# Attention layer: the second stage's first units placed between the first stage's tiles, in one program block, with the variances on ScalarE

## The edit

The first two blocks of the program become one, so that no engine waits for the others between the stages. Units 0 to 7 are put between the tiles: one each after tiles 15, 17, ... 29, all in PSUM banks 6 and 7. For this, q and k of the first blocks are fetched in the midst of the first stage, and the high parts of x lie in q tiles 3 and 4 rather than 2 and 3. The first shift is made and sent out at the last tiles. Units 8 and 9 follow the tiles, units 10 to 21 are done two to a step in the first six steps, and from there one to a step. The variances of the tiles move from a VectorE tensor_scalar to a ScalarE activation.

```diff
+EARLY = TPB
...
-        x_h = q3[2:4]
+        x_h = q3[3:5]
...
+        early_at = tuple(range(TILES - 1 - 2 * EARLY, TILES - 1, 2))
...
+            def unit(j):
+                return j // TPB, j % TPB // QUAD, j % QUAD, bank_sum if j < EARLY else bank_s1 + 2 * (j % 2)
...
+            def before(j):
+                return j - 1 if j < EARLY else j - 2 if j >= EARLY + 2 else -1
...
+            def asked(n):
+                first = EARLY + 2 + 2 * n
+                return (first, first + 1) if first < n + LEAD else (n + LEAD,) if n + LEAD < UNITS else ()
...
+            def settled(n):
+                return n - 3 if n < TPB else n
...
# SyncE, in the first stage
+                    if hb == 2:
                         for par in range(2):
                             sp.wait_ge(a_stored[par], 16 * nstores)
...
                         fetch_kv(sp, 0)
                         fetch_q(sp, 0)
+                    store(sp, hb // 2, hb % 2)
+                    if hb == 3:
                         fetch_q(sp, 1)
+                        fetch_kv(sp, 1)
+                        fetch_q(sp, 2)
+                put_shift(0)
+                store(sp, B - 1, 1)
...
# GpSimd
                 for t in range(TILES):
+                    if t == TILES - 2:
+                        new_shift(0)
+                    if t == TILES - 1:
+                        low_shift(0)
                     rotate(t)
...
# VectorE
-                variance(0)
...
-                variance(1)
...
                     if t % 2 == 0 and t // 2 + 2 < pairs_in:
                         statistics(t // 2 + 2)
+                    if t == TILES - 1:
+                        turn_shift(0)
                     if t >= 2:
                         low_parts(t - 2)
-                    if t % 2 == 0 and t // 2 + 2 < pairs_in:
-                        variance(t // 2 + 2)
+                    if t in early_at:
+                        row_max(early_at.index(t))
+                for j in (EARLY, EARLY + 1):
+                    row_max(j)
+                for n in range(UNITS):
+                    pb, kt = n // TPB, n % TPB
+                    for j in asked(n):
+                        row_max(j)
...
# ScalarE
+                def variance(i):
+                    act.wait_ge(a_norm, i + 1)
+                    if i >= 4:
+                        act.wait_ge(a_rstd, i - 3)
+                    nc.scalar.activation(pair_var[:, i % 4, :],
+                                         pair_stats[:, i % 4, :].rearrange("p (t k) -> p t k", k=3)[:, :, 2],
+                                         ACT.Copy, bias=EPS, scale=1.0 / D).then_inc(a_var, 1)
...
                 for t in range(TILES + 2):
                     if t >= 2:
                         high_parts(t - 2)
+                    if t - 2 in early_at and summed(early_at.index(t - 2)):
+                        sum_exp(early_at.index(t - 2))
+                    if t == TILES - 2:
+                        log_sum(0)
+                    if t == TILES - 1:
+                        high_shift(0)
+                    if t % 2 == 1 and t // 2 + 2 < pairs_in:
+                        variance(t // 2 + 2)
                     if t < TILES:
                         values_out(t)
...
+                    if len(asked(n)) == 2:
+                        sum_exp(asked(n)[0])
+                    elif n + LEAD - 1 < UNITS and summed(n + LEAD - 1):
+                        sum_exp(n + LEAD - 1)
...
# TensorE
                     if t < TILES:
-                        project(t)
+                        project_rows(t)
+                    if t in early_at:
+                        scores_max(early_at.index(t))
+                for j in (EARLY, EARLY + 1):
                     scores_max(j)
                 scores(0)
                 for n in range(UNITS):
                     pb, kt = n // TPB, n % TPB
-                    if n + LEAD < UNITS:
-                        scores_max(n + LEAD)
+                    for j in asked(n):
+                        scores_max(j)
```

More of the change, by code:

```diff
@@ L783, in put_shift, with load, load_dims, load_rows @@
                                 "o (q i c) -> o q i c", q=QUAD, c=SQUARE), rows[0:1, h, k]).then_inc(b_shift[pb % 2], 16)
-                fetch_kv(sp, 1)
-                fetch_q(sp, 2)
+                def load(dst, src):
+                    sp.dma_start(dst, src).then_inc(weights_in, 16)
+                def load_dims(e, lo, hi, done):
+                    sp.dma_start(x_raw[e % 3][:, :, lo:hi],
+                                 x_d[:, :, e * HT + lo:e * HT + hi]).then_inc(done, 16)
+                def load_rows(e):
+                    tiles = slice(pieces[e], pieces[e + 1])
+                    sp.dma_start(xs[:, tiles, :], x_t[:, tiles, :]).then_inc(x_in[e], 16)
@@ new lines, in _ @@
+                load_dims(0, 0, HT // 2, xd_first[0])
+                load_rows(0)
+                load_dims(0, HT // 2, HT, xd_first[1])
+                load_rows(1)
+                for e in (1, 2):
+                    load_dims(e, 0, HT, xd_in[e % 3])
+                    load_rows(e + 1)
+                for e in range(2):
+                    rows = slice(e * QUAD * P, (e + 1) * QUAD * P)
+                    sp.dma_start(wo[e], w_out[rows, :].rearrange("(q p) n -> p q n", p=P)).then_inc(wo_in, 16)
@@ new lines, in _ @@
+                load(bo_row[:, :], b_out.partition_broadcast(P))
+                load(br_row[:, :], b_router.partition_broadcast(P))
+                load(masks_sb[:, :], masks)
+                for c in range(DC):
+                    rows = slice(c * P, (c + 1) * P)
+                    load(wf[:, c, 0:D], w_base[rows, :])
+                    load(wf[:, c, D + R:D + NLR].rearrange("p (e r) -> p e r", r=R),
+                         a_r[:, rows, :].rearrange("e p r -> p e r"))
+                load(wf[:, :, D:D + R], a_s.rearrange("(c p) r -> p c r", p=P))
@@ new lines, in _ @@
+                load(wf[:, :, D + NLR:NF], w_router.rearrange("(c p) e -> p c e", p=P))
+                load(wlr[0:R, :], b_s)
+                load(wlr[R:NLR, :], b_r.rearrange("e r d -> (e r) d"))
+                load(wlr[NLR:NLR + 1, :], b_base.unsqueeze(0))
+                for hb in range(2 * B - 1):
+                    for e in ((3, 4) if hb == 0 else (hb + 4,)):
+                        if e < 2 * B:
+                            sp.wait_ge(a_xl, 2 * (e - 2))
+                            sp.sem_inc(apart, 1)
+                            load_dims(e, 0, HT, xd_in[e % 3])
+                            load_rows(e + 1)
+                    if hb == 2:
+                        for par in range(2):
+                            sp.wait_ge(a_stored[par], 16 * nstores)
+                        sp.wait_ge(consts, nconsts)
+                        sp.sem_inc(apart, 1)
+                        fetch_kv(sp, 0)
+                        fetch_q(sp, 0)
+                    store(sp, hb // 2, hb % 2)
+                    if hb == 3:
+                        fetch_q(sp, 1)
+                        fetch_kv(sp, 1)
+                        fetch_q(sp, 2)
@@ L787, in _ @@
+                put_shift(0)
                 store(sp, B - 1, 1)
-                put_shift(0)
+                sp.wait_ge(a_proj, TILES)
+                sp.sem_inc(apart, 1)
                 fetch_q(sp, 3)
@@ L857, in low_context, with x_low @@
                                             ALU.subtract).then_inc(b_ctx_low, 1)
-                new_shift(0)
-                low_shift(0)
+                nc.gpsimd.memset(qkr[:, :, QK:PC * P], 0.0).then_inc(consts, 1)
+                def x_low(i):
+                    slot, cols = i // 2 % 2, slice(i % 2 * 2 * P, (i % 2 + 1) * 2 * P)
+                    pool.wait_ge(a_xh, i + 1)
+                    if i >= 4:
+                        pool.wait_ge(a_proj, 2 * (i - 4) + 2)
+                    nc.gpsimd.tensor_tensor(x_l[:, slot, :, cols], x_raw[i // 2 % 3][:, :, cols], x_h[slot][:, :, cols],
+                                            ALU.subtract).then_inc(a_xl, 1)
@@ new lines, in deviation, with rotate @@
+                def deviation(i):
+                    pool.wait_ge(a_var, i + 1)
+                    nc.gpsimd.tensor_tensor(pair_rstd[:, i % 4, :], pair_var[:, i % 4, :], neg_half[:, :],
+                                            ALU.pow).then_inc(a_rstd, 1)
+                def rotate(t):
+                    p = t % 2
+                    pool.wait_ge(a_rope, 3 * (t + 1))
+                    if t >= 2:
+                        pool.wait_ge(a_qkt, t - 1)
+                    by_dim = qkr[:, p, 0:QK].rearrange("p (b i h) -> p b h i", i=DK, h=HPG)
+                    c, s = (a[:, p, :].rearrange("p (b h i) -> p b h i", i=DK, h=HPG) for a in (rope_c, rope_s))
+                    nc.gpsimd.tensor_tensor(by_dim, c, s, ALU.add).then_inc(a_roped, 1)
@@ new lines, in _ @@
+                x_low(0)
+                pool.wait_ge(consts, nconsts - KRING)
+                deviation(0)
```

(266 more changed lines are left out.)

445 lines of the change are left out of this document (109 added, 336 removed).

## The program it belongs to

```python
def _layernorm(x, axis=-1, eps=1e-05):
    m = jnp.mean(x, axis=axis, keepdims=True)
    v = jnp.var(x, axis=axis, keepdims=True)
    return (x - m) / jnp.sqrt(v + eps)
...
        qkv = x @ W_attn
...
        q = _apply_rope(q.astype(jnp.float32), sin, cos).astype(x.dtype)
        k = _apply_rope(k.astype(jnp.float32), sin, cos).astype(x.dtype)
        qg = q.reshape(B, N_KV, GROUP, L, D_K)
        scores = jnp.einsum('bkgqd,bkld->bkgql', qg, k) / D_K ** 0.5
        probs = jax.nn.softmax(scores, axis=-1)
        ctx = jnp.einsum('bkgql,bkle->bkgqe', probs, v)
...
        return ctx @ W_out + b_out
...
    x = x + _L0_attn_ref(_layernorm(x, axis=-1), L0_attn_W_attn, L0_attn_W_out, L0_attn_b_out)
    x = x + _L0_ffn_ref(_layernorm(x, axis=-1), L0_ffn_W_base, L0_ffn_b_base, L0_ffn_A_s, L0_ffn_B_s, L0_ffn_A_r, L0_ffn_B_r, L0_ffn_W_router, L0_ffn_b_router)
```

## The kernel as it stood

| What | Value |
|---|---|
| median of 3 runs | 1220.28 us (1217.15 to 1221.63) |
| the profiled execution's own time | 1219.84 us, span 1217.6 us |
| TensorE matmul busy | 1164.8 us, 96% of the span |
| ScalarE busy | 981.3 us, 81% |
| VectorE busy | 853.9 us, 70% |
| GpSimd busy | 817.1 us, 67% |
| row maximum of a unit (line 1120, VectorE) | 512 of 1223 ns |
| summed exponential (line 1032, ScalarE) | 256 of 1093 ns, and 208 ns to read the sum |
| exponential of a step's half (line 1082, ScalarE) | 1024 of 603 ns |

### One profiled run, no edit

The page is one execution under the profiler, slowest core; times in us unless marked ns, Lnnn a source line. Parts: engine busy times, 40 slices in busy tenths (PEclk is TensorE's granted clock), DMA queues, the critical chain, the costliest instruction groups (busy, mean ns, idle before and its releaser), DMA issues. The chain is left out here.

```text
span 1217.6 us, 19594 instructions
## 1 busy us (share of the span) xinstructions
PE 1164.8 (96%) x5896; PEld 498.6 (41%) x5896; DVE 853.9 (70%) x1255; ACT 981.3 (81%) x2025; POOL 817.1 (67%) x844
## 2 busy tenths in 40 slices
PE   6885999999999999999999999999999999999897
PEld 5872223333333333333333333333333333333664
DVE  6987656777777777777777777777776777773586
ACT  3444778999999999999989899999999999998242
POOL 5770887777777777777777777777777777778220
PEclk9995989999999999999999999999999999999999
DMA  8853111111111111111111111111111111100011
GB/s 255 254 182 113 34 28 41 41 42 41 41 42 40 40 39 42 36 37 36 40 40 38 42 42 41 41 41 41 41 41 41 41 41 38 32 3 2 18 61 61
DMA packets 58361, 66.17 MB, mean 54 GB/s; under 512 B 25249, under 2 KB 35730, under 8 KB 58258
## 3 DMA queue, kind: packets, MB, share of 16 engines
q1 hardware_dynamic: 57698, 64.15, 18.8%
q10 hardware_dynamic: 560, 0.79, 0.2%
HBM read 49.17 MB, written 15.73 MB: 53 GB/s over the span
## 5 line engine op out<-in xcount | busy, mean ns | idle before, releaser
L1120 DVE TENSOR_REDUCE negm<-ps 128x1 f32<-128x1024 f32 x512 | 625.1, 1223 | 293.5 <-PE ps L913 293.5
L842 POOL TENSOR_TENSOR key_sums<-key_sums,probs 128x512 f32<-128x512 f32 x384 | 490.4, 1277 | 222.1 <-ACT probs L1082 212.2
L1082 ACT ACTIVATE probs<-ps 128x512 f32<-128x512 f32 x1024 | 558.4, 603 | 80.8 <-PE ps L928 75.0
L941 PE MATMUL ps<-probs,values 128*64 128x512 f32 x2048 | 554.7, 620 | 1.2 <-ACT probs L1082 0.8
L1032 ACT ACTIVATE ps<-ps,negm 128x1024 f32<-128x1024 f32 x256 | 279.7, 1093 | 12.9 <-DVE negm L1120 12.9
L913 PE MATMUL ps<-k,q 48*128 48x512 f32 x1024 | 259.8, 507 | 20.3 <-ACT ps L1032 17.4
L913 PEld LDWEIGHTS ps<-k,q 48*128 48x128 f32 x1024 | 97.4, 188 | 432.5 <-issue 253.1
L928 PE MATMUL ps<-q,k 50*128 50x512 f32 x1024 | 209.3, 405 | 0.3 <-ACT probs L1082 0.2
L941 PEld LDWEIGHTS ps<-probs,values 128*64 128x64 f32 x2048 | 107.6, 136 | 161.0 <-ACT probs L1082 94.8
L965 PE MATMUL ps<-wo_h,late 128*128 128x256 f32 x512 | 123.6, 307 | 0.0
L839 POOL TENSOR_TENSOR key_sums<-probs 128x512 f32<-128x512 f32 x64 | 81.6, 1275 | 54.1 <-ACT probs L1082 54.1
(11 more groups left out here) (88 smaller groups left out, 901.1 us busy)
## 6 DMA issues: line engine op xcount, KB each, us to landing
q<-qk_parts SPq DMA_DIRECT2D x384, 64.0 KB, 2.4
qk_parts<-late SPq DMA_DIRECT2D x16, 512.0 KB, 3.9
k<-qk_parts SPq DMA_DIRECT2D x64, 128.0 KB
k<-qk_parts SPq DMA_DIRECT2D x64, 64.0 KB
q<-shift_rows SPq DMA_DIRECT2D x256, 2.0 KB
out_dram<-values SPq DMA_DIRECT2D x16, 256.0 KB, 2.1
xs<-in_L_attn_x_dram SPq DMA_DIRECT2D x7, 512.0 KB, 6.0
probs<-in_x_dims_dram SPq DMA_DIRECT2D x5, 512.0 KB, 5.5
```

The costliest lines, as they stand in the source:

```text
L842: nc.gpsimd.tensor_tensor(total, total, new, ALU.add).then_inc(b_sum, 1)
L941: mm = nc.tensor.matmul(ps[h * DV:(h + 1) * DV, bank_ctx, :], values[:, rows, g * DV:(g + 1) * DV], probs[:, n % RING, h, :], start=(kt == ...
L1082: nc.scalar.activation(probs[:, n % RING, h, :], ps[:, bank_scores(n, h), :], ACT.Exp).then_inc(b_exp2, 1)
L1120: nc.vector.tensor_reduce(negm[:, pb % 4, j % TPB:j % TPB + 1], ps[:, bank:bank + 2, :], AX.XY, ALU.max, negate=True).then_inc(b_max, 1)
```

## Measured

Run time stayed within half a per cent, down by 0.43%.

The changed kernel takes 1214.73 us (median of 15 runs, 1211.49 to 1216.35) against 1218.19 us (15 runs, 1217.15 to 1222.91): ratio 0.9957 with an interval of 0.9948 to 0.9966. It is faster by 0.43%, where 1204 us was forecast. The profiled execution has a span of 1212.8 us against 1217.6 us.

What follows compares the result with a forecast made beforehand. VectorE was taken to set the tile loop's pace, with the hand-over nearly empty for TensorE. Hand-over 18 us saved, first steps 3 us back, 1 us more gained: 16 us less, 1204 us, range 1198 to 1211 us.

Steps and rivals of the forecast that it cites:

- the hand-over: Between first and second stage: step 0's exponential starts near 98 us instead of 116.24 us, about 18 us earlier.
- the first steps: First six steps of the second pass: six remaining units double up there, giving 3 us back.
- the tiles: Tile loop: VectorE gains eight row maxima, 9.8 us, and loses the variances, 14.0 us; 0 to 2 us gained.
- within 0.5%: Whole kernel: the outcome of a time within 0.5% of the kernel before, given a chance of 0.06.
- The way through DRAM of the shift: Hand-over: the shift's round trip, 5.7 us in the kernel before, should let the shift land near 96.7 us.
- 1 to 2 us of clock: First steps: the half clock ran into them; if TensorE stays busier there, 1 to 2 us more come back.
- the price of a doubled step: First six steps: ScalarE has two exponentials and one summed exponential in each, some 0.5 us over the usual 2.1 us.
- The strongest way to the other side: Tile loop: in-order queues make eight early units cost near 3 us each, 24 against 18 us; about 1226 us; slower 0.03.
- The variances: Tile loop: moving them off VectorE removes 14.0 us of its time, not all usable since TensorE needs about 3.9 us a pair.

## Afterwards

### Why the prediction was wrong

The prediction was 1204 us with a range of 1198 to 1211 us, by 18 us saved at the hand-over, 3 us given back in the first steps, and 1 us gained between the tiles. The kernel took 1214.73 us against 1218.19 us. The direction was right; of the 16 us forecast 3.5 us came, an outcome (within 0.5%) that had been given a chance of 0.06. Two steps of the prediction failed: the tiles and the first steps.

**Main cause.** The units (pieces of the second stage's first pass) that were moved between the first stage's tiles paid back nearly all that they saved, and what was measured is mostly the gain of the variances. With the variances alone moved to ScalarE the kernel took 1213.23 us (ratio 0.9938); with the units alone moved it took 1218.20 us (0.9987); the whole change has 0.9957. The two parts don't add up to the whole (0.62% and 0.13% against 0.43%). Set against the trace with the variances alone, the changed kernel's last tile comes 8.2 us later (95.11 against 86.94 us), its way from there to step 0, the first piece of the second pass, is 18.4 us shorter (7.95 against 26.35 us), and its steps 0 to 33 take 11.1 us longer (79.76 against 68.68 us). That sums to 0.9 us lost at step 33.

**The hand-over, forecast at 18 us: right.** From the last tile's products (the first VectorE instruction of its rotation) to step 0's exponential it took 26.36 us before and 7.95 us after, 18.4 us less. The way through DRAM of the shift, which the second pass takes from the maxima and sums of the first, taken as 5.7 us, took 6.1 us (96.16 to 102.26).

**The tiles, forecast to gain 0 to 2 us: wrong, they lost 5.2 us** (tile 31 at 95.11 against 89.88 us). The step that failed is that it counted only engine time for a unit, VectorE's and TensorE's. That part holds: pairs of tiles with a unit mostly took 4.8 us, as pairs before the change did. What it left out is the wait for the q that unit 0 reads, which is fetched in the midst of the first stage, where the DMA engines were 0.99 busy. It landed after tile 15 was done, and tile 16's matmuls, behind that unit in TensorE's queue, had to wait with it. With 5.78 us of waiting and the lower clock the interval between two tiles was 10.03 us, against 2.38 us with the variances alone. Without the 7.65 us between them the tiles would have ended 2.4 us earlier than before, an estimate. The kernel before, its last tile:

```profile
89.88 0.55 DVE L446 SCALAR_TENSOR_TENSOR rope_c<-ps,pair_rstd,rope_sb 128x320 f32<-128x320 f32 x1 [0.37 <-PE ps L583]
```

With the units after tiles 18 to 29 instead the wait was gone and step 0 came 5.3 us earlier, 4.3 us of it behind tile 15, where that edit acts (1211.77 us, an interval that overlaps the changed kernel's).

**The first steps, forecast to cost 3 us, less 1 to 2 us of clock: wrong, they cost 7.4 us** (steps 0 to 33 took 79.76 against 72.35 us). The step that failed is the price of a doubled step, one with two units, taken from ScalarE's busy time as 2.6 us. The six doubled steps took 3.1 us each, 18.80 us, because one pair of banks goes from matmuls to maximum to summed exponential and back, and no engine in that ring is full: TensorE, VectorE and ScalarE were busy for 13.3 to 14.2 of the 18.8 us. The same six steps took 12.95 us before, so this cost 5.9 us. The prediction also put nothing for the second shift, which the doubling delays: step 8 came 5.04 us after step 7, and steps 6 to 8 took 2.9 us longer than before. From step 8 to step 33 1.3 us came back, at a granted clock of 0.94 against 0.88, which is about the size that was forecast for the clock. The kernel before, steps 6 and 8 (step 0 started at 116.24 us):

```profile
129.19 1.09 ACT L1082 ACTIVATE probs<-ps 128x512 f32<-128x512 f32 x2
...
132.58 1.10 ACT L1082 ACTIVATE probs<-ps 128x512 f32<-128x512 f32 x2
```

With units 8 to 15 put before step 0, which came 4.8 us later by it, steps 0 to 33 took 69.92 us and the kernel 1209.80 us.

**What the two misses cost together.** With both edits, the units after later tiles and units 8 to 15 before step 0, the kernel took 1206.60 us (0.9898), 13.9 us less than the 1220.51 us measured beside it. That this is near the 16 us forecast is partly luck, as other terms make it up: in its trace the hand-over saves 12.4 us (13.94 against 26.36 us), not 18 us, and steps 0 to 33 take 4.0 us less than before (68.31 us), at a granted clock of 0.97 against 0.86, in place of costing 3 us. The Trainium skill, "Perfetto Trace Analysis", section "Optimization Strategy", says that interleaving regimes with different most-contended engines may improve performance. These runs agree for the 18.4 us of the hand-over, and show that it has to be set against the waits that move with the work.

**The strongest way to the other side, near 3 us for each early unit from in-order queues: it did not happen for the units as such.** Seven of them ran beside the tiles at some 0.5 us together (tiles 16 to 31 took 35.4 us, with the variances alone and no units 34.9 us); only the first stalled, on its data.

**The variances, 14.0 us of VectorE's time removed: right as busy time, not as gain.** VectorE's busy time fell by 12.2 us in all. A pair of tiles without a unit went only from 4.77 to 4.51 us, as VectorE then waits for TensorE's products, 0.79 us in the pair shown, and with the variances alone moved the last tile came 2.9 us earlier:

```profile
49.67 0.54 DVE L438 SCALAR_TENSOR_TENSOR rope_c<-ps,pair_rstd,rope_sb 128x320 f32<-128x320 f32 x1
...
52.05 0.55 DVE L438 SCALAR_TENSOR_TENSOR rope_c<-ps,pair_rstd,rope_sb 128x320 f32<-128x320 f32 x1 [0.79 <-PE ps L585]
```

Another 3.7 us came there in steps 0 to 33, with a mean granted clock of 0.97 against 0.86; why the clock differs stays open.

### What to carry to other kernels

Work moved into an idle engine's time brings its own inputs along: before counting the engine time, look up when the data of the first moved piece lands, since its wait holds up what stands behind it in the engine's queue, here for 5.78 us. A catch-up at double rate is priced by the ring that a buffer goes through, not by the busiest engine, and it delays whatever is made from its last piece. Where a change has several parts, run each alone: here the small one by itself gained no less than the whole.

### What the runs showed of the hardware

A VectorE instruction on two elements a partition took 1.22 us, not for its work. In the kernel before, the variance and the GpSimd instruction beside it, on the timeline:

```profile
36.20 1.28 POOL L346 TENSOR_TENSOR late<-probs,q 128x512 fp32r<-128x512 f32 x1
...
36.28 1.22 DVE L413 TENSOR_SCALAR pair_var<-pair_stats 128x2 f32<-128x2 f32 x1
```

It starts 0.08 us behind the GpSimd instruction and ends 0.02 us after it (37.50 against 37.48 us); so it went, within 0.01 us, in each of the six pairs from 30 to 60 us. With the units alone moved, the order of the two decided: where the variance started 0.02 to 0.07 us ahead of that GpSimd instruction, in four pairs, it took 0.15 to 0.16 us, and where it started 0.08 to 0.09 us behind it, in nine, 1.21 to 1.24 us. One of the short ones and its GpSimd instruction:

```profile
68.26 0.16 DVE L735 TENSOR_SCALAR pair_var<-pair_stats 128x2 f32<-128x2 f32 x1
...
68.28 1.30 POOL L610 TENSOR_TENSOR late<-key_sums,q 128x512 fp32r<-128x512 f32 x1
```

On ScalarE it takes 0.20 us, as all instructions of that line in the changed kernel show:

```profile
L924 ACT ACTIVATE pair_var<-pair_stats x16: 203/204/211, 7.1 to 85.9; 128x2 f32<-128x2 f32 x16
```

The Trainium skill, "SBUF — State Buffer", section "SBUF: two separate sides", says that VectorE and GpSimd share a pair of ports as an exclusive lock: a VectorE instruction in a two-port mode that comes second "fully blocks" for the whole of GpSimd's. The trace agrees, 1.22 us behind the GpSimd instruction against 0.16 us ahead of it; which mode the instruction ran in is not shown. The blocked time is counted as busy in the profile, so the 14.0 us that VectorE was busy with the sixteen variances before (875 ns each on average) were largely waiting: at 0.16 us each they would be 2.6 us, an estimate.
